# Attention input by token-major projections, with rotary factors on half heads and parts turned into stacks

**Profiler page.** One profiled execution on the slowest core, in us unless ns is written; L12 is line 12 of the kernel. 1 busy time (PEld: TensorE's weight loads), 2 busy tenths in 40 slices (PEclk: granted clock), 3 DMA queues, 4 the chain that ended last, 5 costly groups with the idle time before them and its releaser, 6 DMA issues.

```text
span 79.7 us, 1290 instructions; the slowest of 8 cores (77.4 to 79.7 us)
## 1 busy us (share of the span) xinstructions
PE 66.2 (83%) x463; PEld 50.1 (63%) x463; DVE 54.9 (69%) x141; ACT 41.6 (52%) x84; POOL 17.8 (22%) x24
## 2 busy tenths in 40 slices
PE   2914999997399999988769999999999999998700
PEld 1202538995399637857549969687646799976600
DVE  4957999999999596999897665834112407996220
ACT  4208996999991001035618865746621348972100
POOL 5700165666377303044600000000000000000300
PEclk9999999999999999999999999999999999999995
DMA  0899999500000000000000000000000000000022
GB/s 3 223 143 306 330 294 308 202 0 0 4 8 0 0 0 0 0 0 0 0 4 0 8 0 0 0 0 0 0 0 0 8 0 0 0 0 0 0 71 69
DMA packets 2022, 3.95 MB, mean 50 GB/s; under 512 B 224, under 2 KB 480, under 8 KB 2016
## 3 DMA queue, kind: packets, MB, share of 16 engines
q1 hardware_dynamic: 1872, 3.61, 15.6%
q10 hardware_dynamic: 144, 0.26, 1.3%
HBM read 3.60 MB, written 0.26 MB: 49 GB/s over the span
## 4 chain that ended last, share of the span: by engine, by line
issue 53%; DVE 27%; DMA 7%; POOL 4%; PE 2%; ACT 1%; POOLq 1%; DVEq 1%
DMA x<-hidden 7%; DVE prob L694 6%; DVE w_signed L702 3%; DVE ul L721 2%; DVE prob L701 2%; DVE bn L660 2%; DVE x L752 2%; DVE table L878 2%; DVE swapped L814 1%; ACT hi L617 1%; POOL rot_s L969 1%; POOLq L75 1%; DVE xl L709 1%; POOL rot L976 1%; POOL lo L978 1%
## 5 line engine op out<-in xcount | busy, mean ns | idle before, releaser
L938 POOL TENSOR_TENSOR w<-prob,w_signed 128x512 fp32r<-128x512 bf16 x8 | 9.9, 1238 | 12.2 <-DVE w_signed L702 12.2
L604 ACT ACTIVATE prob<-ps 128x512 f32<-128x512 f32 x16 | 8.9, 596 | 5.3 <-PE ps L425 5.3
L206 PE MATMUL ps<-filler 128*128 128x512 bf16 x27 | 9.9, 501 | 1.5 <-DVE filler L755 1.5
L858 DVE TENSOR_REDUCE nmax<-ps 128x2 fp32r<-128x512 f32 x16 | 10.1, 684 | 1.2 <-PE ps L399 1.1
L248 PE MATMUL ps<-w,uh 128*128 128x256 f32 x32 | 8.5, 300 | 2.0 <-DVE ul L721 2.0
L943 POOL TENSOR_TENSOR gain<-ms,neg_half 128x2 f32<-128x2 f32 x2 | 1.4, 705 | 36.1 <-DVE ms L736 35.0
L236 PE MATMUL ps<-xh,w 128*128 128x256 f32 x32 | 8.3, 339 | 0.0
L248 PEld LDWEIGHTS ps<-w,uh 128*128 128x128 f32 x32 | 6.0, 188 | 2.9 <-DVE ul L721 2.5
L248 PE MATMUL ps<-w,ul 128*128 128x256 f32 x32 | 7.8, 278 | 0.0
L399 PE MATMUL ps<-k_st,q_st 128*128 128x512 f32 x16 | 6.4, 419 | 1.2 <-DVE nmax L858 1.0
L721 DVE TENSOR_TENSOR ul<-u,uh 128x512 fp32r<-128x512 f32 x8 | 7.0, 887 | 0.4
(11 more groups left out here) (111 smaller groups left out, 139.3 us busy)
## 6 DMA issues: line engine op xcount, KB each, us to landing
wfc<-w_fc SPq DMA_DIRECT2D x4, 256.0 KB, 6.1
wproj<-w_proj SPq DMA_DIRECT2D x4, 256.0 KB, 8.0
rope_sb<-rope SPq DMA_DIRECT2D x1, 512.0 KB, 9.4
wqkv<-w_qkv SPq DMA_DIRECT2D x1, 448.0 KB, 8.9
x<-hidden ACTq DMA_DIRECT2D x1, 256.0 KB, 5.7
wo<-w_o SPq DMA_DIRECT2D x1, 256.0 KB, 9.6
y<-x SPq DMA_DIRECT2D x2, 128.0 KB, 2.9
```

The costliest lines, as they stand in the source:

```text
L206: e.matmul(ps[:, bank, :], filler[:, 0:P], filler[:], start=True, stop=True, skip_group_check=True)
L604: e.activation(prob[:, :, w, :], halves(ps[:, ST_BANK[w % NST], :]), ACT.Exp, scale=HD ** -0.5).then_inc(a["exp_done"], 1)
L858: e.tensor_reduce(nmax[:, hp, t, :], halves(ps[:, MAX_BANK[m % NMAX], :]), AX.X, ALU.max, negate=True).then_inc(a["max_done"], 1)
L938: e.tensor_tensor(chunk_out(c), halves(w_mark[:, c, :]), halves(w_signed[:, c, :]), ALU.mult).then_inc(tern_done, 1)
```

**Old kernel.**

| what | us |
|---|---|
| median of 3 runs (lowest, highest) | 81.94 (81.81, 82.63) |
| the profiled execution | 81.46 |
| its span on the slowest core (8 cores: 77.4 to 79.7) | 79.7 |
| busy PE / PE weight loads | 66.2 / 50.1 |
| busy DVE / ACT / POOL | 54.9 / 41.6 / 17.8 |
| granted TensorE clock, mean by core, as a share of full speed | 0.957 to 1.000 |

**Task.**

```python
x = x + 0.5 * ffn(layernorm(x))
x = x + attention(layernorm(x))
x = x + 0.5 * ffn(layernorm(x))

def attention(h):
    q, k, v = (h @ Wq), (h @ Wk), (h @ Wv)       # 16, 4, 4 heads of 16
    q, k = rope(q), rope(k)                      # x0*cos - x1*sin, x0*sin + x1*cos on 8 of 16
    attn = softmax(q @ k.T / 4)                  # k and v repeated 4 times
    return (attn @ v) @ Wo
```

**Modification.** The mean is no longer subtracted from x. In its place the projection weights are centred on chip: `centring` is the identity less 1/256, and PE multiplies `wqkv` by it into `wc`, ahead of the first block's output products. x is turned as it is. Projections come out with tokens on the partitions, ACT scales them by the reciprocal deviation of the token (now one number a partition), and the rotation works on 8 of 16 numbers of each head with a table of 16 KB instead of 512 KB. The high part is written in all its copies by ACT and the low part by DVE (by GpSimd for the second queries), and plain turns by PE replace the selection products. The centred, turned x that the residual needs later, `xc`, is made by four more PE products. Ten fillers of PE (`keep_busy`) ahead of the turns become three, and three more are gone. The constants `ones` and `pick` are made at the start.

The longer runs of removed lines are left out below, as they stand in the kernel above; so are declarations and the new layout of the table on the host.

```diff
@@ -44,8 +44,9 @@
-QQ, KK, VV = 0, 256, 384
-WCOLS = 448
+KCOL, QCOL, RCOL, WCOLS = 0, 64, 192, 384
+ROWS = ((0, NT * HQ // 2), (NT * HQ // 2, NT * HQ), (NT * HQ, NT * (HQ + HKV)))
+FIRST, SECOND, KEYS = 0, 1, 2
@@ -63,9 +64,9 @@
 SUM_BANK = (0, 1)
 TURN_BANK, H_BANK, Y_BANK, SSQ_BANK = (2, 3), (4, 5, 6, 7), (2, 4), 3
 ROWS_BANK = 0
-XT_BANK, K_BANK, V_BANK, Q_BANK = (0, 1), 4, 5, (6, 7)
-RSTD_BANK = 3
-KSEL_BANK, QSEL_BANK = (0, 2), (1, 3, 5, 5)
+WC_BANK = (5, 6)
+XT_BANK, KP_BANK, QP_BANK, RP_BANK, XC_BANK = (0, 1), (2, 4), (6, 7), (3, 3), 5
+KT_BANK, QT_BANK = (0, 2), (1, 6, 5, 5)
 MAX_BANK, ST_BANK, O_BANK, X_BANK = (4, 0, 7), (6, 1, 3, 2), 5, 3
 XN_BANK = (0, 1)
 NMAX, NST = len(MAX_BANK), len(ST_BANK)
...
@@ -191,6 +191,26 @@
         def inputs_psum(ph, k):
             return ps[:, TURN_BANK[k], 0:S] if ph == 0 else ps[:, XN_BANK[k], 0:S]
+        def rotary(group, tensor, d0, d1):
+            return tensor[:, ROWS[group][0]:ROWS[group][1], d0:d1].rearrange("p (t h) d -> p t h d", t=NT)
+        def factors(group, i, d0, d1):
+            heads = (ROWS[group][1] - ROWS[group][0]) // NT
+            return rope_sb[:, :, i, d0:d1].unsqueeze(2).to_broadcast([P, NT, heads, d1 - d0])
+        def part_of(group, part):
+            if group == KEYS:
+                return k_parts[:, :, :, part, :]
+            return q_parts[:, ROWS[group][0]:ROWS[group][1], part, :, :]
+        def copies_of(group):
+            g0, g1 = ROWS[group]
+            return qk[:, g0:g1, :].unsqueeze(2).to_broadcast([P, g1 - g0, 4 if group == KEYS else 2, HD])
         def high_on_act(ph):
@@ -223,6 +243,17 @@
                         mm = e.transpose(ps[:, banks[k], P * t:P * t + P], xn[:, t, P * k:P * k + P], ident[:])
                         if t == NT - 1:
                             mm.then_inc(ln_sem[n]["turned"], 1)
+            def centre_weights(k_out):
+                if k_out == 0:
+                    e.wait_ge(wqkv_in, 16)
+                    e.wait_ge(centring_made, 2)
+                e.wait_ge(ffn_sem[0]["relu_done"], 2 + k_out)
+                for k in range(KD):
+                    mm = e.matmul(ps[:, WC_BANK[k_out], 0:WCOLS], centring[:, int(k != k_out), :], wqkv[:, k, :],
+                                  start=k == 0, stop=k == KD - 1)
+                mm.then_inc(a["wcp_done"], 1)
             def hidden_pair(ph, pair):
                 s = ffn_sem[ph]
@@ -314,6 +345,8 @@
             hidden_pair(0, 3)
             sum_squares(1)
             group_sums(7)
+            for k in range(KD):
+                centre_weights(k)
             project_pair(0, 0)
             sum_squares(2)
             project_pair(0, 1)
@@ -322,55 +355,58 @@
             project_pair(0, 3)
...
+            keep_busy(3, H_BANK[3])
             for t in range(NT):
...
+                e.wait_ge(ffn_sem[0]["x_done"], t + 1)
                 for k in range(KD):
...
+                    mm = e.transpose(ps[:, XT_BANK[t], P * k:P * k + P], x[:, t, P * k:P * k + P], ident[:])
+                mm.then_inc(ln_sem[1]["turned"], 1)
+            def project(bank, col, width, done):
+                for t in range(NT):
+                    e.wait_ge(a["xt_done"], t + 1)
+                    e.wait_ge(a["wc_done"], KD)
+                    for k in range(KD):
+                        mm = e.matmul(ps[:, bank[t], width * t:width * t + width], xt[:, k, P * t:P * t + P],
+                                      wc[:, k, col:col + width], start=k == 0, stop=k == KD - 1, skip_group_check=True)
+                    mm.then_inc(a[done], 1)
+            project(KP_BANK, KCOL, HKV * HD, "kp_done")
+            project(QP_BANK, QCOL, P, "qp_done")
+            project(RP_BANK, RCOL, P + HKV * HD, "rp_done")
+            def centred_inputs():
+                for k_out in range(KD):
+                    for k in range(KD):
+                        mm = e.matmul(ps[:, XC_BANK, S * k_out:S * k_out + S], centring[:, int(k != k_out), :], xt[:, k, :],
+                                      start=k == 0, stop=k == KD - 1, skip_group_check=True)
+                mm.then_inc(a["xcp_done"], 1)
+            def stack_keys(c):
+                e.wait_ge(a["klo_done"], 1)
+                for j in (2 * c, 2 * c + 1):
+                    for t in range(NT):
+                        rows = k_parts[:, HKV * t + j, :, :, :].rearrange("p c a d -> p (c a d)").bitcast(F32)
+                        mm = e.transpose(ps[:, KT_BANK[c], S * (j % 2) + P * t:S * (j % 2) + P * t + P], rows, ident[:])
+                mm.then_inc(a["kt_done"], 1)
             def stack_queries(n, c):
                 if n == 0:
-                    e.wait_ge(a["lo_done"], 2)
+                    e.wait_ge(a["qlo_done"], 1)
                 else:
-                    e.wait_ge(a["lo2_done"], 1)
+                    e.wait_ge(a["rlo_done"], 1)
                     if c == 0:
-                        e.wait_ge(a["va_done"], NT)
+                        e.wait_ge(a["xc_done"], 1)
                     else:
                         queries_stacked(1, 0)
                 for i in range(2):
...
+                    for t in range(NT):
+                        h = ROWS[n][0] + HQ // 2 * t + 2 * (2 * c + i)
+                        rows = q_parts[:, h:h + 2, :, :, :].rearrange("p h a c d -> p (h a c d)").bitcast(F32)
+                        mm = e.transpose(ps[:, QT_BANK[2 * n + c], S * i + P * t:S * i + P * t + P], rows, ident[:])
+                mm.then_inc(a["qt_done"], 1)
             def queries_stacked(n, c):
                 if (n, c) == ON_DVE:
@@ -392,8 +428,6 @@
                 if hp == 2 and t == 0:
                     e.wait_ge(a["kst_done"], 2)
                     e.wait_ge(a["kst_dve"], 2)
-                if m == 2:
-                    e.wait_ge(a["rotc_done"], 3)
                 if m >= NMAX:
                     e.wait_ge(a["max_done"], m - NMAX + 1)
                 e.matmul(ps[:, MAX_BANK[m % NMAX], :], q_st[:, hp, P * t:P * t + P],
@@ -404,8 +438,9 @@
                 j = hp % HKV
                 if hp == 0:
                     e.wait_ge(dve_const, 2 + NT)
-                    e.wait_ge(a["rotc_done"], 2)
+                    e.wait_ge(a["qst_dve"], 1)
                 if hp == 1:
+                    e.wait_ge(a["va_done"], NT)
                     queries_stacked(0, 1)
                     e.wait_ge(a["kst_done"], 2)
                     e.wait_ge(a["kst_dve"], 2)
...
@@ -487,9 +522,10 @@
                 if gp == 1:
                     mm.then_inc(a["wo_done"], 1)
-            keep_busy(3, ST_BANK[3])
-            stack_keys()
+            centred_inputs()
+            stack_keys(0)
             stack_queries(0, 0)
+            stack_keys(1)
             stack_queries(0, 1)
             for m in range(NMAX):
                 maxima_scores(m)
@@ -575,6 +611,9 @@
             hidden_pair(0, 2)
             hidden_pair(0, 3)
+            for k in range(KD):
+                e.wait_ge(a["wcp_done"], k + 1)
+                e.activation(wc[:, k, :], ps[:, WC_BANK[k], 0:WCOLS], ACT.Copy).then_inc(a["wc_done"], 1)
             e.wait_ge(wo_in, 16)
             for gp in range(2):
                 e.activation(wo_c[:, gp, :], wo[:, gp, :], ACT.Copy, scale=-1.0 / D,
@@ -583,20 +622,34 @@
                 e.wait_ge(a["wom_done"], gp + 1)
                 e.activation(wo_c[:, gp, :], wo[:, gp, :], ACT.Identity,
                              bias=wo_mean[:, gp:gp + 1]).then_inc(a["woc_done"], 1)
-            e.wait_ge(ln_sem[1]["turned"], 1)
-            e.activation(xt[:, 0, :], ps[:, XT_BANK[0], 0:S], ACT.Copy).then_inc(a["xt_done"], 1)
+            for t in range(NT):
+                e.wait_ge(ln_sem[1]["turned"], t + 1)
+                e.activation(xt[:, :, P * t:P * t + P], halves(ps[:, XT_BANK[t], 0:D]), ACT.Copy).then_inc(a["xt_done"], 1)
+            def scaled(bank, width, group, source, done):
+                heads = (ROWS[group][1] - ROWS[group][0]) // NT
+                for t in range(NT):
+                    e.wait_ge(a[source], NT if bank[0] == bank[1] else t + 1)
+                    r0 = ROWS[group][0] + heads * t
+                    e.activation(qk[:, r0:r0 + heads, :].rearrange("p h d -> p (h d)"),
+                                 ps[:, bank[t], width * t:width * t + HD * heads], ACT.Copy,
+                                 scale=rstd[:, t:t + 1]).then_inc(a[done], 1)
+            def high_parts(group, rotated, done):
+                e.wait_ge(a[rotated], 1)
+                e.activation(part_of(group, 0), copies_of(group), ACT.Copy).then_inc(a[done], 1)
             def stacked_keys(c):
-                e.wait_ge(a["ksel_done"], c + 1)
+                e.wait_ge(a["kt_done"], c + 1)
                 if c == 0:
                     e.wait_ge(k_zeros, 2)
-                e.activation(k_st[0:STACK, 2 * c:2 * c + 2, 0, :], halves(ps[0:STACK, KSEL_BANK[c], :]),
+                e.activation(k_st[0:STACK, 2 * c:2 * c + 2, 0, :], halves(ps[0:STACK, KT_BANK[c], :]),
```

(172 more changed lines are left out.)

18 lines of the change are left out of this document (removed).

**After the run.** The edit saved 3.9% of the run time.

The changed kernel takes 78.17 us (78.02 to 78.38) against 81.93 us (81.81 to 82.63), a ratio of 0.961 with a 95% interval of 0.957 to 0.965.

What follows compares the result with a forecast made beforehand. The prediction took the serial chain from first feed-forward block to first maximum as the bound, with TensorE then letting the stacking begin; 81.94 - 1.9 + 0.1 is 80.1 us, 8 times in 10 within 79.1 to 81.2.

Steps and rivals of the forecast that it cites:

- what bounds the stretch: Before the first maximum: TensorE, not VectorE, lets the stacking begin, at 34.7 us against 36.08.
- the gain reaches the end: Attention from the first maximum on: unchanged, so the 1.9 us saved there should all reach the end.
- the second half of the queries: GpSimd's half of the queries: ready near 39.3 us, when first wanted, so nothing is given back.
- VectorE's work: Beside the projections: both rotations done at 32.5 us on VectorE, the low parts, 0.68 us each, at 33.9.
- the size of the saving at the first maximum: First maximum over scores: at 37.7 us against 39.66, 1.9 us saved.
- the start of the projections: After the first update: turns start from the updated x at about 28.6 us, twelve projections run from 29.8 to 33.0.
- the four groups of turns and their copies: Stacking ahead of the first maximum: four groups of 0.6 us, with copies on two engines, bring it to 37.7.
- the term for the centring of the weights: First block's output products: four centring products, 2.6 to 2.8 us, push the first by about 1.0, adding 0.1 at the end.
- The feared fall behind 28 us: TensorE at half speed from 28 us with fewer fillers: time about 85.0 us; slower by over 1% had chance 0.07.

**Why the prediction was right in direction and wrong in size.**

**The main cause.** The kernel became 3.8 us faster (81.93 to 78.17) chiefly because the way from the updated x to the first maximum over scores shrank from 11.96 to 9.21 us on every core, and the attention behind it kept its length (14.9 us of maxima, 15.0 before). From the first update of x to the update in the second block it was 47.75 us and is 44.90. With the mean again subtracted ahead of the turns, on plain weights, and the rest of the change kept, the kernel took 79.18 us and the first maximum came at 10.53 us. So 1.32 us of the 2.75 are that the turns no longer wait for mean and subtraction, net of the four products that make the centred inputs in their place. The other 1.43 us are two things. About 0.8 are the rotation by tokens, with short rows and plain turns in place of tables, shuffles and selection products. About 0.6 are nine constants: VectorE used to write them between its last copy into the stacked queries and the first maximum, and now writes them at the start; from that copy's start to the first maximum it was 1.22 us and is 0.61, on every core and in the run with the mean subtracted too. No run moved the constants alone; the 0.6 is read from the traces, in which VectorE does nothing else between the two.

**Right: what bounds the stretch, and that the gain reaches the end.** The prediction said that all of the saving at the first maximum would arrive, as the attention behind it is unchanged, and that the second half of the queries, made on GpSimd, would be in time. Both held. It also said that the extra products on TensorE, not VectorE, would let the stacking begin. With the four products for the centred inputs moved away, the stacking turns began 0.8 us earlier and the first maximum came at 8.84 us instead of 9.21; the time did not fall (78.44 us), as the products then stood ahead of the first scores. VectorE's work was sized well: both rotations were done 4.9 us after the update where 4.8 was put. The Trainium skill, VectorE: DVE Perf Modes, in its section on the fixed extra latency of instructions that read the SBUF, gives (N + 151)/0.96 ns for a full-precision addition of two tensors. By that the 64 numbers of the rotated keys take an estimated 224 ns and 512 numbers 691 ns; the trace agrees, with 0.23 and 0.68 us.

**Wrong: the size of the saving at the first maximum.** The prediction put the first maximum 10.0 us after the update began (37.7 against 27.7) and the saving at 1.9 us; it came at 9.21, and 2.75 were saved. One step holds 0.65 of the 0.8 us between 10.0 and 9.21: the start of the projections. The prediction let the turns start when both halves of x were updated, 0.9 us after the update began, and the projections 1.2 us later, at 2.1. In the trace the turns of the first half started 0.54 us after the update began, as soon as that half was written, and the projections 0.91 us later, at 1.45. The rest is that the four groups of turns and their copies took 2.84 us where 3.0 was put. The prediction's list of what the change removes did not name the constants, 0.6 us of the way before. Behind the first maximum another 0.1 us was saved (maxima 15.0 us before, 14.9 after).

**Wrong: the term for the centring of the weights.** The prediction let these four products push the output products of the first block by 1.0 us and the update by 0.1. The update wasn't pushed: from the first statistics of x to the update it took 21.2 us at the least with the products and without them, since the update waited for its gain from GpSimd (0.89 us). The first output product came 6.14 to 6.40 us before the update with them and 6.45 to 6.46 with them left out, a push of 0.1 to 0.3. Two errors made the 1.0. The idle time of 1.76 us starts only behind the modelled end of the group sum, so that TensorE could take work about 0.3 us or more earlier; and each product was priced by dividing a busy time by its count (0.65 to 0.7 us), while four follow each other within 2.5 us (19.57 to 22.05), 0.62 each.

**Missed: the clock ahead of the change.** The prediction saw only a risk of a lower clock. In fact the kernel before lost clock where the change helps. On three of its eight cores TensorE, having waited 1.9 to 2.1 us for VectorE ahead of the first output product, was granted only half clock (1.2 GHz) soon after it had gone on, between 21.3 and 25.2 us, and the output products then took 7.18 us to the update instead of 6.46. The centring products fill that wait, and after the change no core falls there. With eight fillers in the same place and nothing else, the kernel before took 80.54 us against 81.44 beside it: by the ratio of undisturbed executions 0.5 us, with an interval of 0.1 to 0.9. The Trainium skill, TensorE: Matmul & The Clock Gate, in Part 1, says that the clock is throttled by default and that activity releases it. The rows agree as far as the clock fell on 4 of 16 cores with the wait left empty, over two kernels, and on none of 32 with work in it. They show no fixed rule: five cores of the kernel before kept full clock through the wait, four of them with 1.8 to 2.0 us of it. The feared fall behind 28 us, with fewer fillers, didn't come: from the update to the first maximum the granted clock is 1.00 on every core.

**The sum.** 2.85 us of the way between the updates and about 0.5 us for the filled gap make some 3.4 of the 3.8 us. The remaining 0.4 is within the interval of the run with the fillers and was not traced to a cause; it is also no more than the kernel before differed between two sessions (81.93 and 81.44 us). The smaller table of rotary factors isn't seen in it: the least time from the first statistics of x to the update stayed 21.2 us. A single pair of executions differs by more than that for other reasons. The time of the slowest core holds the moment at which x landed: the first statistics came 4.5 to 7.3 us after the start over the cores after the change. In the profiled pair, 81.46 and 78.26 us, the 3.20 us of the slowest cores are 2.83 between the updates and 1.14 for a longer end before (4.27 against 3.13 us from the second block's update on), less 0.77 for the later update. The long end is that one core's: the seven others took 3.08 to 3.13 us.

**What to carry to other kernels.**

Before pricing work that is put into an idle stretch of TensorE, read from when the engine could take it and what it delays: here 2.5 us of products in a wait shown as 1.76 us pushed what followed by 0.1 to 0.3 us and the end of the stage not at all, as the update waited for another engine; and no core lost its clock there. Lay two traces over each other at an event of the stage in question, on all cores, before comparing the slowest ones. Where a chain bounces between engines for small data, changing the layout so that a scale becomes one number a partition and rows get short is worth doing beside taking a whole step off the chain: about 0.8 and 1.3 us here. And look at what else an engine does just ahead of the step that everything waits for: nine small constants, written there for no need, cost 0.6 us.

**What the runs showed of the hardware.**

With TensorE idle for 1.8 to 2.1 us in the same place (1.0 on one core), its granted clock fell to half soon afterwards on three cores of eight in one execution of the kernel before, and on one of eight in the changed kernel without the weight centring; with that stretch filled it fell there on none of 32 cores. A fall cost about 0.72 us of the output products behind it. Full-precision products followed each other at 0.62 us for 384 columns. GpSimd's operations of two tensors took 0.29 us for 64 numbers a partition, 0.45 for 128 and 1.28 for 512. The stretches between the two updates repeated within 0.06 us over the cores of a run that kept full clock, while the first statistics of x spread over 2.8 us.
